# Projecting the last head pair's last four value pieces in its own period

**Profile.** One profiled execution on the slowest core, in us unless ns is written; L12 is line 12 of the kernel. 1 busy time (PEld: TensorE's weight loads), 2 busy tenths in 40 slices (PEclk: granted clock), 3 DMA queues, 4 the chain that ended last, 5 costly groups with the idle time before them and its releaser, 6 DMA issues.

```text
span 1269.4 us, 31193 instructions; the slowest of 8 cores (1261.8 to 1269.4 us)
## 1 busy us (share of the span) xinstructions
PE 1203.3 (95%) x12544; PEld 710.7 (56%) x12544; DVE 466.3 (37%) x933; ACT 668.3 (53%) x764; POOL 258.7 (20%) x320
## 2 busy tenths in 40 slices
PE   2788999999999999999999989999999999999997
PEld 1565675867758576675755544444444444444443
DVE  5874233342333333333246737512221221122112
ACT  4766888888888888888876631111211121112111
POOL 2022212132122221220015787401000100000001
PEclk9999999999999999999989989999999999999999
DMA  8764444546454444441032237731443144315401
GB/s 269 231 213 122 150 143 149 187 123 194 114 172 164 134 157 137 157 154 29 9 109 72 70 100 235 249 119 50 150 151 115 50 166 149 100 54 173 153 22 63
DMA packets 70813, 170.03 MB, mean 134 GB/s; under 512 B 24208, under 2 KB 24464, under 8 KB 70672
## 3 DMA queue, kind: packets, MB, share of 16 engines
q1 hardware_dynamic: 70672, 168.04, 41.1%
HBM read 136.55 MB, written 27.26 MB: 129 GB/s over the span
## 4 chain that ended last, share of the span: by engine, by line
PE 90%; DVE 4%; issue 2%; ACT 1%; DMA 1%; SPq 0%; DVEq 0%; POOL 0%; ACTq 0%; POOLq 0%
PE ps L732 26%; PE ps L561 14%; PE ps L754 12%; PE ps L605 11%; PE ps L636 11%; PE ps L551 9%; PE ps L646 4%; DVE bst_sb L839 1%; DMA xt<-x 1%; PE ps L717 1%; PE ps L531 1%; DVE rg L922 1%; PE ps L656 0%; ACT xn L775 0%; ACT pt L797 0%
## 5 line engine op out<-in xcount | busy, mean ns | idle before, releaser
L797 ACT ACTIVATE pt<-ps 128x1024 bf16<-128x1024 f32 x576 | 528.9, 974 | 112.8 <-PE ps L605 101.6
L732 PE MATMUL ps<-x2t,gu 128*128 128x512 bf16 x1536 | 336.8, 381 | 0.2 <-DVE x2t L954 0.2
L732 PEld LDWEIGHTS ps<-x2t,gu 128*128 128x128 bf16 x1536 | 150.3, 98 | 180.4 <-issue 3.6
L816 ACT ACTIVATE sil<-ps 128x512 bf16<-128x512 f32 x96 | 57.3, 597 | 294.3 <-PE ps L732 294.3
L636 PEld LDWEIGHTS ps<-vg,pt 128*128 128x128 bf16 x4352 | 168.9, 98 | 65.1 <-issue 34.2
L561 PE MATMUL ps<-xatt,wsl 128*128 128x512 bf16 x768 | 195.4, 384 | 4.8 <-DVE kt L862 3.8
L636 PE MATMUL ps<-vg,pt 128*128 128x65 bf16 x4352 | 186.2, 194 | 13.9 <-DVE on L926 9.6
L605 PE MATMUL ps<-qt,kt 64*128 64x256 bf16 (+1 forms) x2304 | 171.3, 267 | 5.0 <-ACT gates_sb L785 1.9
L1010 DVE TENSOR_TENSOR hT<-sil,ps 128x512 bf16<-128x512 bf16 x96 | 66.0, 688 | 253.4 <-ACT sil L816 253.4
L754 PE MATMUL ps<-wd,hT 128*128 128x512 bf16 x720 | 156.1, 379 | 0.0
L551 PE MATMUL ps<-wsl,xatt 128*128 128x128 bf16 x2048 | 133.8, 219 | 0.3 <-DVE vg L868 0.3
(11 more groups left out here) (56 smaller groups left out, 626.2 us busy)
## 6 DMA issues: line engine op xcount, KB each, us to landing
gu<-gub SPq DMA_DIRECT2D x96, 512.0 KB, 3.3
xt<-x SPq DMA_DIRECT2D x32, 512.0 KB, 6.5
stage<-wqkv SPq DMA_DIRECT2D x24, 512.0 KB, 5.1
stage<-wgate SPq DMA_DIRECT2D x24, 512.0 KB, 6.0
stage<-wup SPq DMA_DIRECT2D x24, 512.0 KB, 6.1
gub<-wbf SPq DMA_DIRECT2D x48, 256.0 KB, 5.9
stage<-wdown SPq DMA_DIRECT2D x24, 512.0 KB, 6.1
rowbuf<-x SPq DMA_DIRECT2D x16, 512.0 KB, 3.7
```

The lines of the kernel that those rows point to most:

```text
L732: m = t.matmul(ps[:, 2 * (n % 2) + w, :], gu[:, n % 4, w, dc, :], x2t[:, c, dc, :], start=(dc == 0), stop=(dc == DC - 1))
L797: a.activation(out=dst, in_=src, func=AF.Exp, scale=0.125)._wait_ge(qk_ok, tile + 1).then_inc(exp_ok, 1)
L816: a.activation(out=sil[:, n % 2, :], in_=ps[:, 2 * (n % 2), :], func=AF.Silu, scale=DEQ).then_inc(silu_ok, 1)
```

**Timings so far.**

| what | value |
|---|---|
| time, median of three | 1271.3 us |
| profiled execution: its time, span of its slowest core (core 3) | 1270.95 us, 1269.4 us |
| busy share of the span: TensorE, ScalarE, VectorE, GpSimd | 95%, 53%, 37%, 20% |
| share of the chain that ended last: TensorE, VectorE | 90%, 4% |
| exp, mean of 576 | 974 ns, 528.9 us in all |
| 16 matmuls of one half of a v piece, near 642 us | 1.07 us |
| 650 to 655 us, first batches of the last period: TensorE busy, granted clock | 4.71 of 5 us, 0.55 |
| 655 to 660 us: TensorE busy, granted clock | 5.00 of 5 us, 1.00 |

**Reference program.**

```python
x = x + layernorm(attention(layernorm(x)))   # 16 heads of 64, causal, sigmoid gate per head
x = x + layernorm(ffn(layernorm(x)))         # int weights, hidden 3072
# attention:
x = rmsnorm(tokens, norm_w)
q, k, v = x @ Wq, x @ Wk, x @ Wv
attn = softmax(causal(q @ k.T * 64 ** -0.5))
out = (sigmoid(x @ Wg) * (attn @ v)) @ Wout
# ffn:
h = silu(x @ wg.T) * (x @ wu.T)
out = h @ wd.T
```

**Modification.** In the seventh period only 16 of the last pair's 20 pieces are projected, so 32 halves over 36 batches in place of 40: four batches that held two halves now hold one, and four that held one hold none. The last four v pieces (tokens 2048 to 4095) are projected in the first four batches of the eighth period, one whole piece (32 matmuls) in each, ahead of that batch's products. The products wait for those pieces from slot 4 on, the first output projection for all of them.

```diff
--- before.py
+++ after.py
@@ -48,8 +48,16 @@
                + [("v", p) for p in range(NSB)])
 NPIECE = len(PIECES_NEXT)
 NKQ = 12
-UNITS_BY_BATCH = [min(2 * NPIECE, -(-2 * NPIECE * (b + 1) // BATCHES_PER_GROUP))
-                  for b in range(BATCHES_PER_GROUP)]
+NLATE = 4
+
+
+def units_by_batch(n):
+    return [min(2 * n, -(-2 * n * (b + 1) // BATCHES_PER_GROUP))
+            for b in range(BATCHES_PER_GROUP)]
+
+
+UNITS_BY_BATCH = units_by_batch(NPIECE)
+UNITS_BEFORE_LAST = units_by_batch(NPIECE - NLATE)
 
 
 WUNITS = [("w", 0, k) for k in range(3)] + [("wg",)]
@@ -115,9 +123,10 @@
 
     g, b = divmod(n, BATCHES_PER_GROUP)
     if g + 1 >= NG:
-        return []
-    u0 = UNITS_BY_BATCH[b - 1] if b else 0
-    return [(g + 1, u // 2, u % 2) for u in range(u0, UNITS_BY_BATCH[b])]
+        return [(g, NPIECE - NLATE + b, half) for half in range(2)] if b < NLATE else []
+    upto = UNITS_BEFORE_LAST if g + 2 == NG else UNITS_BY_BATCH
+    u0 = upto[b - 1] if b else 0
+    return [(g + 1, u // 2, u % 2) for u in range(u0, upto[b])]
 
 
 def build_program():
@@ -613,7 +622,7 @@
             def weighted(b):
                 g, nb = divmod(b, BATCHES_PER_GROUP)
                 if nb == 0:
-                    t.wait_ge(proj_ev, NPIECE * (g + 1))
+                    t.wait_ge(proj_ev, NPIECE * (g + 1) - (NLATE if g == NG - 1 else 0))
                     if g == 0:
                         t.wait_ge(ones_ok, 1)
                 for k in range(2):
@@ -622,6 +631,8 @@
                     slot = NSB * g + j
                     if i == 0 and slot >= 1:
                         t.wait_ge(on_ok, slot)
+                    if i == 0 and g == NG - 1 and j >= NSB - NLATE:
+                        t.wait_ge(proj_ev, NPIECE * g + NKQ + j + 1)
                     if i >= 2 * j:
                         t.wait_ge(mask_ok, 2 * slot + (i - 2 * j) + 1)
                     else:
@@ -669,6 +680,7 @@
                     if part == 0:
                         if unit == 0:
                             t.wait_ge(w_cv, WINDEX[("wo", DC - 1)] + 1)
+                            t.wait_ge(proj_ev, NPIECE * NG)
                         elif unit >= 2:
                             t.wait_ge(wo_ev, unit - 1)
                         if unit == 1:
```

**Estimate beforehand.** TensorE was taken to bound the seventh period, with ScalarE's exps the floor close beneath. A gain of 3.8 us there less a 1.7 us loss in the eighth, about 2 us, gave 1269.2 us from 1271.3, range 1266.0 to 1272.0.

**After the run.** The kernel needs nearly the same time, 0.27% less.

The changed kernel takes 1270.14 us against 1273.8 us for the kernel before (medians of 21 runs each). Some executions fall into a slower state, in which the cores of one die show a lower clock; the ratio compares the others alone and is 0.9973, with a 95% interval of 0.9964 to 0.9982. By this ratio the change makes the kernel 3.4 us faster (2.3 to 4.6), where 1269.2 us from a base of 1271.3, 2.1 us faster, was forecast.

What follows compares the result with a forecast made beforehand.

Steps and rivals of the forecast that it cites:

- The gain in the seventh period: Seventh period: with eight halves of pieces gone, it ends only about 3.8 us earlier.
- the gain of a batch that loses its only half: Seventh period, four batches: the exps hold each at 1.95 us, so at most 0.07 us each, 0.3 us together.
- The gain of a batch that goes from two halves to one: Seventh period, four batches: each falls from 2.89 to 2.02 us on TensorE, 0.87 us each, 3.5 us together.
- The loss in the eighth period: First four batches of the eighth period: 13.1 us with the pieces against 11.4 before, a loss of 1.7 us.
- the batch with a piece in it: Eighth period, first four batches: about 2.8 us each with a whole piece, 11.2 us for four.
- The mechanism: Eighth period, first batches: TensorE stays busy, the normalization hides behind the projection and the clock should hold.
- What follows: Everything behind the first four batches of the eighth period: shifted as a whole.
- The sum: Whole kernel: 3.8 us gained less 1.7 us lost, about 2 us gained, from 1271.3 to 1269.2 us.
- The slower end: Eighth period: pieces wait for VectorE's queued copies, waits stay beside 7.6 us of added projection; near 1275 us, no separate chance.

**Why the prediction was right in direction and short in size.**

A period is the 36 batches, of two score tiles each, of one pair of heads; while it runs, TensorE also projects the next pair, by halves of pieces, before the change one or two to a batch. The query rows come in 8 slots; at the end of each VectorE normalizes its sums, and a DMA transposes them for the output projection.

Main cause: TensorE bounds the seventh period, and taking eight halves of value pieces out of it gains 5.36 us; put into the first four batches of the eighth period, the same 7.8 us of matmuls cost only 2.32 us, because TensorE had been waiting in that place, in part at half clock. Measured from first exp to first exp the seventh period went from 76.34 to 71.63 us, and the last emptied batch, behind the eighth's first exp, gained another 0.65 us. With the four pieces left out altogether the seventh period was just as short (71.61 us) and the kernel 6.9 us faster; with the four pieces added to an unchanged seventh period the next eight batches took 22.19 us in place of 19.87 and the kernel was 1.3 us slower; with the same amount of filler in the seventh to tenth batches of the eighth period, where TensorE is full, it was 7.4 us slower.

- The gain in the seventh period, forecast at 3.8 us, was too small: it was 5.36. The step that failed is the gain of a batch that loses its only half, put at no more than 0.07 us because two exps back to back take 1.95 us. It measured 0.62 us each for three of them (1.87 us between leaving out two pieces and leaving out four) and 0.65 us for the fourth. The 1.95 us are those of two full tiles. Over all tiles, the half ones at slot ends included, the mean is 528.9 us / 288 batches = 1.84 us, and ScalarE had not been full: in 566 to 636 us it waited 8.4 us for scores on the slowest core before, and 4.2 us on that of the changed kernel. The scores run a batch ahead of the products, so that an empty batch takes its time from those gaps and need not last as long as its own two exps: in the changed kernel one took 1.04 us and the batch behind it 2.27.
- The gain of a batch that goes from two halves to one, forecast at 0.87 us, was right for three of the four, inside the period, and too much on average, 0.71 us (2.86 us for four). The difference lies at the start of the period, where the second half had been hiding a wait for the normalization of a short slot: with two pieces left out TensorE waits 0.55 us for it (core 5).
- The loss in the eighth period, forecast at 1.7 us, was too small: the four pieces by themselves cost 2.32. The term that was short is the batch with a piece in it, put at 2.8 us; the four batches behind the first piece took 11.67 us, 2.92 each. And the 11.4 us that these batches took before, read on one core, were 11.0 us in the mean of the eight. That the stage from exp to exp shows 1.67 us is no hit, for it holds the gain of the last emptied batch. The mechanism was as forecast: the pieces fill the waits for the normalizations (0.70 and 1.65 us on the slowest core before), TensorE is busy for 4.98 of 5 us and the granted clock stays at 1.00 from 637 to 655 us. Without them, before and with the pieces left out, it falls to half on every one of the eight cores.
- What follows was forecast to be shifted as a whole: in the mean 0.64 us were given back, most of it by one core. There TensorE waited 3.9 us at the start of the feed-forward stage for the transposed last slot. No run parts the change from chance here: one execution of each kernel was profiled, and such a wait of over 3 us came on none of the eight cores before, on one after, on three with two pieces left out, on none in either of the runs that left out four or added four, and on two with the filler in the full batches. One side effect of the change costs nothing here: the first two loads of x wait for its last piece and go out 12.2 us into the eighth period in place of 8.0, but GpSimd starts on these rows only at 20.6 us (18.1 to 20.0 before).
- The sum, 2.1 us forecast against 2.4 by the stages (5.36 - 2.32 - 0.64), came out as near as that by luck: the gain was 1.6 us short, and the loss and the rest 0.6 us each, the other way.
- The slower end, with waits of the first batches left standing beside the added work, did not come: the copies out of PSUM never held TensorE for more than 0.23 us there on the slowest core, and 0.45 us on any.

The lines of that one core, from its chain that ended last (start, length, what):

```profile
707.41 5.48 DMA rowbuf<-x
713.03 2.35 POOL x L487
...
747.64 2.36 POOL x L487
750.06 0.33 SPq L374
750.48 3.58 DMA oall<-on
754.06 0.25 issue
754.31 6.14 PE ps L657 x16
```

A block of rows of x lands 5.48 us after its issue (the median of such loads before is 3.7), GpSimd's work on these rows runs with next to no break from 713 to 750 us, and the last slot's transpose (`oall<-on`) stands in the queue behind a load that waits for that work. By stages the change is worth 2.4 us, by the timed runs 3.4 (2.3 to 4.6); the single profiled executions, with their cores apart by some us at this seam, do not say more closely.

**What to carry to other kernels.**

Move work from a stage that its engine bounds to one where that engine waits, and price the two ends apart: what the first gives back per instruction, and what the second has to spare, by its idle time and by its clock. For the floor that another engine sets beneath the first stage take that engine's mean over the whole stage and its idle time there, not the length of its longest pair of instructions: with buffers between the two, one short batch borrows from its neighbours. Draw the borders of a stage where the engine that bounds it starts and ends the moved work; drawn at the first exp, the border put 0.65 us of the gain here into the wrong stage. And see what stands in a shared queue behind the stage, since a gain of some us can end in a wait there.

**What the runs showed of the hardware.**

In the kernel before, TensorE was busy for 2.65 of the 5 us from 645 us on, in the first batches of the eighth period, and the granted clock fell to 0.55 in the next 5 us, that is to 1.2 GHz for most of them; eight matmuls of the output projection took 2.77 us there, and 1.90 at 2.4 GHz. With the four value pieces left out they took 3.60 us. The Trainium skill (TensorE: Matmul & The Clock Gate, section "What's actually happening") says that the throttled state is the default and that activity releases it; the traces agree, since with the pieces in the same batches (4.98 of 5 us busy) the clock stayed at 1.00 on all eight cores, and eight matmuls in that place took 1.89 us (core 1). So the four pieces bought back a part of their own price, 0.87 us on these eight matmuls, which a count of matmuls alone would not have shown. No run parts what the clock hides of the four pieces from what the filled waits hide.
